# Maximum over the partitions in a Perceiver cross-attention: eight TensorE transposes per unit, or 32x32 block transposes on VectorE

**Profiler page.** One profiled execution on the slowest core, in us unless ns is written; L12 is line 12 of the kernel. 1 busy time (PEld: TensorE's weight loads), 2 busy tenths in 40 slices (PEclk: granted clock), 3 DMA queues, 4 the chain that ended last, 5 costly groups with the idle time before them and its releaser, 6 DMA issues. The chain is left out here.

```text
span 1678.3 us, 27290 instructions
## 1 busy us (share of the span) xinstructions
PE 1632.5 (97%) x8912; PEld 1295.5 (77%) x8912; DVE 1216.5 (72%) x1747; ACT 988.1 (59%) x1671; POOL 968.4 (58%) x622
## 2 busy tenths in 40 slices
PE   5999999999999999999999999999999997989999
PEld 4777778777777787777777877777777764788888
DVE  3867776777687777777777777877787886956555
ACT  3666665666566666665666666666666661443332
POOL 2657665766566657565657565756575764832120
PEclk9999999999999999999999999999999998989999
DMA  5202020202020202020101011101011002001110
GB/s 186 79 10 70 10 70 11 70 10 70 12 70 10 70 10 69 11 69 10 44 30 53 25 48 32 48 33 48 32 48 32 20 1 81 1 20 45 50 37 25
DMA packets 59337, 70.20 MB, mean 42 GB/s; under 512 B 3632, under 2 KB 58304, under 8 KB 59200
## 3 DMA queue, kind: packets, MB, share of 16 engines
q1 hardware_dynamic: 59200, 68.49, 13.0%
HBM read 67.43 MB, written 1.05 MB: 41 GB/s over the span
## 5 line engine op out<-in xcount | busy, mean ns | idle before, releaser
L269 POOL TENSOR_TENSOR pT_lo<-pex,pT_hi 128x512 fp32r<-128x512 f32 (+1 forms) x416 | 598.0, 1448 | 248.0 <-ACT pT_hi L337 245.5
L331 ACT ACTIVATE sT<-ps_s 128x512 f32<-128x512 f32 (+1 forms) x416 | 247.5, 595 | 453.8 <-DVE smax L472 350.6
L435 DVE TENSOR_TENSOR acc<-acc,pex 128x512 f32<-128x512 f32 (+1 forms) x352 | 363.9, 1034 | 0.1
L553 PE MATMUL ps_s<-qk_hi,ctxT_hi 128*128 128x512 f32 (+1 forms) x832 | 339.9, 409 | 7.7 <-issue 2.8
L567 PE MATMUL ps_o<-pT_hi,ctx_hi 128*128 128x512 f32 (+1 forms) x832 | 333.3, 401 | 4.6 <-POOL pT_lo L269 3.5
L472 DVE TENSOR_TENSOR smax<-ps_s,smax 128x512 f32<-128x512 f32 (+1 forms) x352 | 241.4, 686 | 125.4 <-PE ps_s L553 122.6
L553 PE MATMUL ps_s<-qk_lo,ctxT_hi 128*128 128x512 f32 (+1 forms) x832 | 329.8, 396 | 0.0
L567 PE MATMUL ps_o<-pT_lo,ctx_hi 128*128 128x512 f32 (+1 forms) x832 | 329.6, 396 | 0.0
L553 PE MATMUL ps_s<-qk_hi,ctxT_lo 128*128 128x512 f32 (+1 forms) x832 | 328.8, 395 | 0.0
L567 PE MATMUL ps_o<-pT_hi,ctx_lo 128*128 128x512 f32 (+1 forms) x832 | 327.1, 393 | 0.0
L461 DVE TENSOR_TENSOR pex<-sT,ps_m 128x512 f32<-128x512 f32 (+1 forms) x416 | 277.4, 673 | 8.1 <-PE ps_m L592 6.6
(11 more groups left out here) (160 smaller groups left out, 1897.3 us busy)
## 6 DMA issues: line engine op xcount, KB each, us to landing
ctx_raw<-in_ctx_dram SPq DMA_DIRECT2D x64, 384.0 KB, 3.7
ctxT_raw<-in_ctxT_dram SPq DMA_DIRECT2D x48, 384.0 KB, 4.0
w_raw<-in_experts_dram SPq DMA_DIRECT2D x10, 768.0 KB, 4.7
ctxT_raw<-in_ctxT_dram SPq DMA_DIRECT2D x16, 449.0 KB, 3.4
ctx_raw<-in_ctx_dram SPq DMA_DIRECT2D x16, 65.0 KB
wq<-in_Wq_dram SPq DMA_DIRECT2D x1, 1024.0 KB, 5.6
wkT<-in_WkT_dram SPq DMA_DIRECT2D x1, 1024.0 KB, 8.1
wv<-in_Wv_dram SPq DMA_DIRECT2D x1, 1024.0 KB, 8.7
```

Source lines behind the costliest of these rows:

```text
L269: pool.tensor_tensor(pT_lo[0:w, m0 % NH_, :], pex[0:w, m0 % NP_, :], pT_hi[0:w, m0 % NH_, :].bitcast(F32), ALU.subtract).then_inc(lo_done, 1)
L331: act.activation(sT[0:w, c, :], ps_s[0:w, BANK[c], :], ACT.Copy).then_inc(s_ready, 1)
L435: dve.tensor_tensor(acc[0:wk, :], q, p, ALU.add).then_inc(acc_done, 1)
L553: last = pe.matmul(ps_s[0:w, BANK[c], :], a[:, t, keys(c)], b[:, u0 % 2, t, u0 // 2 % 2, :], start=t == 0 and k == 0, stop=t == KT - 1 and ...
```

**Old kernel.**

| | us |
|---|---|
| median of 3 runs | 1679.17 |
| lowest, highest | 1678.08, 1682.43 |
| the profiled execution's own time | 1680.06 |
| its span in the trace | 1678.3 |
| TensorE busy (PE) | 1632.5 (97%) |
| VectorE busy (DVE) | 1216.5 (72%) |
| ScalarE busy (ACT) | 988.1 (59%) |
| GpSimd busy (POOL) | 968.4 (58%) |
| in the stretch 100 to 1350 us: PE, DVE, ACT, POOL busy | 1247.19, 948.89, 806.88, 796.50 of 1250.00 |

**Reference program.**

```python
x = x + xattn(layernorm(x), ctx, Wq, Wk, Wv, Wo)
    q = (x @ Wq).reshape(B, L, H, DH).transpose(0, 2, 1, 3)
    k = (context @ Wk)...; v = (context @ Wv)...
    scores = einsum('bhld,bhrd->bhlr', q, k) * SCALE
    attn = softmax(scores, axis=-1)          # over the 1601 context rows
    out = einsum('bhlr,bhrd->bhld', attn, v)
    return out.transpose(0, 2, 1, 3).reshape(B, L, INNER) @ Wo
x = x + self_attention(layernorm(x), ...)
x = x + experts(layernorm(x), ...)
```

**Modification.** The four transposes of `smax`, and the four of `cmax`, leave TensorE. VectorE transposes `smax` by 32x32 blocks into `ps_c`, reduces each row of 32 (the maximum within a group of 32 partitions, 16 columns of results), copies the four groups of partitions side by side onto 32 partitions, takes the maximum of the four, copies it back to the other three groups, and transposes its broadcast by blocks into `ps_c`. Each step waits for the one before by a semaphore of VectorE's own. In VectorE's order all of it stands at slot 0, where the reduction stood, ahead of the last accumulation of the unit before.

```diff
-        cmax = sb("cmax", [P, 4])
+        cmaxT = sb("cmaxT", [P, 16])
+        cmax4 = sb("cmax4", [32, 4, 16])
+        cmax1 = sb("cmax1", [P, 16])
...
                 if c == 0 and weighed(u0):
-                    dve.wait_ge(maxT_ps, i * 4 + u0)
-                    dve.tensor_reduce(cmax[:], ps_c[:].rearrange("p (j q) -> p j q", j=4), AX.X, ALU.max
-                                      ).then_inc(cmax_ready, 1)
+
+                    k = i * 4 + u0
+                    dve.wait_ge(max_done, i * 48 + (12 * (u0 - 1) + 12))
+                    wait(dve, sub_done, i * (4 * NC) + NC * (u0 - 1))
+                    dve.transpose(ps_c[:], smax[:]).then_inc(max_turned, 1)
+                    dve.wait_ge(max_turned, k)
+                    dve.tensor_reduce(cmaxT[:], ps_c[:].rearrange("p (j q) -> p j q", j=16), AX.X, ALU.max
+                                      ).then_inc(max_quarters, 1)
+                    dve.wait_ge(max_quarters, k)
+                    for g in range(4):
+                        last = dve.tensor_copy(cmax4[:, g, :], cmaxT[32 * g:32 * g + 32, :])
+                    last.then_inc(max_moved, 1)
+                    dve.wait_ge(max_moved, k)
+                    dve.tensor_reduce(cmax1[0:32, :], cmax4[:].rearrange("p g j -> p j g"), AX.X, ALU.max
+                                      ).then_inc(max_joined, 1)
+                    dve.wait_ge(max_joined, k)
+                    for g in range(1, 4):
+                        last = dve.tensor_copy(cmax1[32 * g:32 * g + 32, :], cmax1[0:32, :])
+                    last.then_inc(max_copied, 1)
+                    dve.wait_ge(max_copied, k)
+                    dve.transpose(ps_c[:], cmax1[:].unsqueeze(2).to_broadcast([P, 16, 32])).then_inc(cmax_ready, 1)
...
                     if c == 0:
-                        dve.wait_ge(cmax_ps, i * 4 + u0)
+                        dve.wait_ge(cmax_ready, i * 4 + u0)
...
-                        wait(dve, maxT_ps, i * 4 + u0)
+                        wait(dve, max_turned, i * 4 + u0)
...
-                if weighed(u0) and c == 0:
-                    v0 = u0 - 1
-                    pe.wait_ge(max_done, i * 48 + (12 * v0 + 12))
-                    wait(pe, sub_done, i * (4 * NC) + NC * v0)
-                    for j in range(4):
-                        last = pe.transpose(ps_c[:, P * j:P * j + P], smax[:, P * j:P * j + P], ident[:])
-                    last.then_inc(maxT_ps, 1)
...
-                if weighed(u0) and c == 0:
-                    pe.wait_ge(cmax_ready, i * 4 + u0)
-                    for j in range(4):
-                        last = pe.transpose(ps_c[:, P * j:P * j + P], cmax[:, j:j + 1].to_broadcast([P, P]), ident[:])
-                    last.then_inc(cmax_ps, 1)
```

More of the change, by code:

```diff
@@ L111, in cross_attention @@
         max_done = sem("max_done")
-        maxT_ps = sem("maxT_ps")
+        max_turned = sem("max_turned")
+        max_quarters = sem("max_quarters")
+        max_moved = sem("max_moved")
+        max_joined = sem("max_joined")
+        max_copied = sem("max_copied")
         cmax_ready = sem("cmax_ready")
-        cmax_ps = sem("cmax_ps")
         sub_done = sem("sub_done")
```

**Estimate beforehand.** TensorE was taken to bound the kernel until about 1,356 us; of 22 us of removed transposes, 16 tight units at 0.2 us and 16 at 0.70 gain 3 + 11 = 14 us, so 1664 us, range 1655 to 1677.

**Effect.** Change in run time: +5.2%.

| | before | after |
|---|---|---|
| median of four executions, us | 1680.45 | 1767.93 |
| lowest, highest | 1678.08, 1682.43 | 1765.1, 1773.6 |
| span of the profiled execution | 1678.3 | 1763.2 |
| TensorE busy in 100 to 1350 us | 1247.19 | 1182.74 |

The ratio is 1.0525 (95% interval 1.0492 to 1.0559): 87 us slower, where 14 us faster was forecast. TensorE, which was idle for 3 us between 100 and 1350 us, is now idle for 67 of these 1250 us.

The account below looks back on a forecast made before the run.

Parts of the forecast that it names:

- TensorE sets the end, and the eight transposes cost it 0.70 us per unit: TensorE, busy 1247.19 of 1250 us, bounds the kernel until about 1,356 us; removing its transposes frees 22 us over 32 units.
- The sum of the chain, 3.2 us: VectorE's added transposes, reductions and small copies per unit: 3 x 0.72 + 0.45 + 0.25 + 0.35 = 3.2 us.
- Only the first product can be held up: At a unit's first weighted product, behind VectorE's subtraction: that comes up to 1 us later, or about 1 us sooner.
- Even units gain 0.2 us, odd ones 0.70: 16 units, mostly where GpSimd splits keys first, gain 0.2 us each, the other 16 0.70: 3 + 11 = 14 us.
- The 15.5 us of waits for `pT_lo` before the change: TensorE's existing waits at the first weighted product, 15.5 us in all, taken as grounds for 16 units gaining only 0.2 us.
- A block transpose at half pace: Slower rival on VectorE: 32x32 transposes at half pace, chain 1.2 us longer, twice; +21 us, 1700 us; chance of slower 0.08.

**Why the prediction was wrong.**

**Main cause of the outcome.** The chain on VectorE took about 5.4 us per unit (3.77 us without the hold, and 53.5 / 32 us of hold), not 3.2, mostly because its seven small copies were held while GpSimd ran: 89.0 us of copies in the run (51.4 + 37.6), where the same 224 moves written as maxima over one element took 35.5 us. The 45 of the 224 copies that began while GpSimd was working took 0.83 to 1.78 us and each ended 0.02 to 0.03 us behind the end of a GpSimd operation; the other 179 took no more than 0.2 us. With the copies written as these maxima over one element and nothing else changed the kernel took 1687.61 us in place of 1767.93, a loss of 9 us to the kernel before (ratio 1.0042, interval 1.0025 to 1.0059) instead of 87. The 53.5 us held on VectorE became about 79 us of the kernel's time (87.5 less 8.5) because TensorE waited behind the chain and then, behind most of the longer waits, ran at 1.2 GHz for a while (granted clock 0.50, matmuls 0.43 us apart in place of 0.23). By the balance of a unit the waits cost 2.31 us, the clock, as what is left over, 1.03 us, and the transposes gave back 0.70 us.

**TensorE sets the end, and the eight transposes cost it 0.70 us per unit.** Right in the main. The balance above does not test the 0.70 us, because its clock term is what was left over. The run with the copies as maxima does: between 100 and 1350 us TensorE had the full clock there (1.00) and was busy for 1224.84 of 1250 us, and a unit took 42.16 us ((1358.3 - 51.4) / 31 by the large reductions), so 41.31 us of work where it was 41.94 before. That is 0.63 us less.

**The sum of the chain, 3.2 us.** This is the step that failed. The forecast priced seven copies at 0.80 us from small operations on 7 columns, of another kind, that had run while GpSimd was idle (its last operation ended at 1381.5 us, and they began at 1382.15); the copies took 2.8 us per unit on average (89.0 / 32). The accumulation's own rows before the change were the warning: the same operation over 512 columns, whose operands all lie in SBUF, varied from 0.67 to over 2 us, while the subtraction and the running maximum, with an operand in PSUM, never left 0.62 to 0.69 us. Without the hold, with maxima in place of the copies, the chain took 3.77 us, so 0.57 us more than forecast remained: the seven small moves took 1.24 us with their waits, not 0.80.

**Only the first product can be held up.** Wrong: the forecast looked only at the first product of the new unit with `ps_o`, which hangs on the subtraction. TensorE's column sums of the last accumulation, which stands behind the chain in VectorE's order, were the first to wait: 65.6 us in all. The trace of the kernel before already showed how close they were:

```profile
813.02 1.94 DVE L435 TENSOR_TENSOR acc<-acc,pex 65x512 f32<-65x512 f32 x1
815.54 0.65 PE L583 MATMUL ps_x<-acc,ones 128*64 128x256 f32 x4
```

The sums began 0.58 us behind the end of the accumulation (814.96), and the accumulation was now to stand behind a longer chain. That this order is not the cause by itself was shown by moving either side. With the accumulation ahead of the chain the kernel took 1745.8 us, with the sums twelve matmuls (about 2.8 us) later in TensorE's order 1741.76 us; in both, more than 60 us of waits came back at the first product, where the forecast had looked, nearly two thirds of them through GpSimd's `pT_lo` and the rest through ScalarE's copy of the finished `ps_o`, which it had not counted.

**Even units gain 0.2 us, odd ones 0.70.** Not borne out even with the copies written as maxima: TensorE's matmuls still waited 15.3 us for the accumulation and 13.6 us for `pT_lo`, so the 22 us of transposes were given back and a little more. With the sums moved as well the first wait went and the second rose to 27.0 us (1691.6 us): at 3.77 us the chain is too long for the slack that this boundary has. The 15.5 us of waits for `pT_lo` before the change, by which the forecast judged that slack, were misread: 12.1 us of them were waits of 26 weight loads, and TensorE's matmuls waited 3.5 us, in 6 places. The sum is 1 us off as well: 14 us from 1679.17 give 1665, not 1664.

**A block transpose at half pace.** Did not happen: the transpose took 0.72 us for 128x512, the plain reduction of the same size 0.69 us.

With the copies as maxima, about half of what was left lies in the last unit. In the profiled execution, 8.1 us longer than the one before, the stretch behind the last unit's large reduction is 3.9 us longer (1358.3 to the end at 1686.4, 328.1 us, where before it was 1354.1 to 1678.3, 324.2 us). There TensorE has no scores of a next unit to compute; it waited 3.35 us for the accumulation and then ran at the lower clock (0.50 from 1363.5 to 1366.5 us), and VectorE's copy of the finished `ps_o` began 9.30 us behind the reduction, where before it was 5.39 us.

Not settled: that GpSimd's work is what holds the copies rests on the ends that coincide, in all 45 cases, and on the reductions that go free; a run without GpSimd's work was not tried.

**What to carry to other kernels.**

Before work goes from a full engine to an idle one, find every consumer that stands behind it in the new engine's order, not only the consumer of its result: here the accumulation behind the chain fed TensorE as well. Price a small copy between SBUF tiles on VectorE by rows that were taken while GpSimd works, since what counts is how long GpSimd's running operation still has to go, not the 16 columns. And where moving one wait makes another of the same size, the late producer is to be shortened, not the order.

**What the runs showed of the hardware.**

A VectorE copy of 32x16 float32 between SBUF tiles, 0.16 us alone, took up to 1.78 us while GpSimd ran; a maximum over one element that moves the same data took 0.156 to 0.163 us in each of 224 cases, 131 of them while GpSimd worked. A 32x32 block transpose of 128x512 float32 from SBUF to PSUM took 0.72 us, also from a source broadcast along 32 columns (0.73 us). After 2.66 us without work TensorE's next matmuls were granted half the clock (0.50 in 863.3 to 866.0 us), though not always: behind another wait of 2.66 us, at 140.4 us, it stayed at full speed (1.00 in 140.4 to 150 us). The Trainium skill's page "TensorE: Matmul & The Clock Gate", section "What's actually happening", calls the lower clock the default state that activity releases. In every case between 100 and 1440 us the lower clock stood behind a wait of TensorE between two units, and at about 1.03 us per unit it added nearly half of what the waits themselves cost.
